# Splitting the weight tiles once and reading the parts back from HBM in a matmul kernel

### What does this kernel compute?

```python
# x (32, 128, 2048) f32
def layer0(x, session_ids, channel_counts, seq_lens, W_sess, b_sess, W2, b2):
    xm = x * cmask[:, :, None]
    h = jnp.einsum('bct,bch->bht', xm, W_sess[session_ids]) + b_sess[session_ids][:, :, None]
    h = jax.nn.gelu(h, approximate=False)
    out = jnp.einsum('bht,hs->bst', h, W2) + b2[None, :, None]
    return out * tmask[:, None, :]

def layer1(x, language_ids, W, Wr, A, B):            # W (2048, 2048), Wr (8, 2048), A (8, 16, 2048)
    base = jnp.einsum('btd,od->bto', x, W)
    logits = jnp.einsum('btd,ed->bte', x, Wr) + bias_of_language
    topw, topi = jax.lax.top_k(logits, 2)
    gates = jnp.sum(one_hot(topi, 8) * softmax(topw)[..., None], axis=-2)
    h = jnp.einsum('btd,erd->bter', x, A)
    return base + 2.0 * jnp.einsum('bter,bte,eor->bto', h, gates, B)

x = x + layer0(x, itok_B_0_7, _lenS, itok_B_2182_4065, ...)
x = x + layer1(x, itok_B_0_7, ...)
```

### Which lines change?

RAW_SLOTS goes from 10 to 4 and SPLIT_SLOTS from 4 to 8. w_hi and w_lo become two halves of one tile, w_split. In group 0 the units are loaded and split as before, and SyncE also stores each pair of parts to a tensor in HBM, split_kept. From group 1 on SyncE loads head and rest of a unit in one transfer (512 KB at 512 columns) into the slot of the ring, as soon as the unit eight before it is used; ScalarE and VectorE have no weight work there, and TensorE waits for the load. Group 0 comes out of the engines' loops as code of its own (on SyncE group 1 too). Loads of x are issued at unit 13 of the pass before, stores and loads of bt at other places of the order.

```diff
@@ -47,8 +47,8 @@
 LOAD = 2
-RAW_SLOTS = 10
-SPLIT_SLOTS = 4
+RAW_SLOTS = 4
+SPLIT_SLOTS = 8
 AHEAD = 3
@@ -75,8 +75,7 @@
         w_raw = sb("w_raw", [P, RAW_SLOTS, CHUNK])
-        w_hi = sb("w_hi", [P, SPLIT_SLOTS, CHUNK], F32R)
-        w_lo = sb("w_lo", [P, SPLIT_SLOTS, CHUNK], F32R)
+        w_split = sb("w_split", [P, SPLIT_SLOTS, 2, CHUNK], F32R)
         bt_raw = sb("bt_raw", [P, CHUNK])
@@ -117,6 +116,9 @@
+        split_kept = nc.dram_tensor("split_kept", (UNITS, P, 2, CHUNK), F32, kind="Internal").ap()
+        w_hi, w_lo = w_split[:, :, 0, :], w_split[:, :, 1, :]
         first_rows = [rows[:, 0], rows[:, 1], x1t[:, 2], x1t[:, 3]]
@@ -187,9 +191,13 @@
+        def stores_of_slot(v):
+            return v // SPLIT_SLOTS + 1
         def loads_of_slot(g, v):
-            return (UNITS // RAW_SLOTS) * g + v // RAW_SLOTS + 1
+            return (UNITS // SPLIT_SLOTS) * (g - 1) + v // SPLIT_SLOTS + 1
@@ -284,9 +292,23 @@
-                c, k, slot = v // KT % PASSES, v % KT // LOAD, v % RAW_SLOTS
+                c, k, slot = v // KT, v % KT // LOAD, v % RAW_SLOTS
                 source = w_side[k] if c == 0 else w_end[k] if c == PASSES - 1 else w_mid[c - 1, k]
                 sp.dma_start(w_raw[:, slot:slot + LOAD, 0:width(v)], source).then_inc(w_loaded[v % RAW_SLOTS // LOAD], DMA)
+            def store_split(v):
+                sp.dma_start(split_kept[v, :, :, 0:width(v)], w_split[:, v % SPLIT_SLOTS, :, 0:width(v)].bitcast(F32)
+                             ).then_inc(split_stored[v % SPLIT_SLOTS], DMA)
+            def load_split(g, v):
+                slot = v % SPLIT_SLOTS
+                if isinstance(g, int) and g == 1:
+                    sp.wait_ge(split_stored[slot], DMA * stores_of_slot(v))
+                sp.wait_ge(w_used, USED0 + unit_no(g, v) - SPLIT_SLOTS + 1)
+                sp.dma_start(w_split[:, slot, :, 0:width(v)].bitcast(F32), split_kept[v, :, :, 0:width(v)]
+                             ).then_inc(split_loaded[slot], DMA)
@@ -302,24 +324,45 @@
                                  staged[:, b, :]).then_inc(stored[b], DMA)
-            def steps(first_g, start, end):
-                for v in range(start, end):
-                    g, c, u = first_g + v // UNITS, v // KT % PASSES, v % KT
-                    last = isinstance(g, int) and g == GROUPS - 1
-                    if u == 0 and c < GROUP and not last:
-                        next_sample(g, c)
-                    if v % LOAD == LOAD - 1 and not (last and v % UNITS + RAW_SLOTS >= UNITS):
-                        sp.wait_ge(w_lo_ready, unit_no(g, v % UNITS) + 1)
-                        load_w(v + 1 - LOAD + RAW_SLOTS)
-                    if u == 4 and c > 1:
-                        store(g, c - 1)
-                    if u == 4 and c == 0 and v >= UNITS:
-                        store(g - 1, PASSES - 1)
-                    for e in bt_splits(c, u - 2):
-                        if not last or e + 1 < CHUNKS:
-                            sp.wait_ge(bt_lo_ready, CHUNKS * g + e + 1)
-                            load_bt((e + 1) % CHUNKS)
+            def first_group():
+                for v in range(AHEAD, UNITS + AHEAD):
+                    if v < UNITS:
+                        sp.wait_ge(w_lo_ready, v + 1)
+                        store_split(v)
+                        if v % LOAD == LOAD - 1 and v + 1 - LOAD + RAW_SLOTS < UNITS:
+                            load_w(v + 1 - LOAD + RAW_SLOTS)
+                    n = v - AHEAD
+                    if n + SPLIT_SLOTS >= UNITS:
+                        load_split(1, n + SPLIT_SLOTS - UNITS)
+                    others(0, n // KT, n % KT)
+            def others(g, c, u):
+                last = isinstance(g, int) and g == GROUPS - 1
+                if u == 13 and c + 1 < GROUP and not last:
+                    next_sample(g, c + 1)
+                if u == 13 and c + 1 == PASSES and not (isinstance(g, int) and g >= GROUPS - 2):
+                    next_sample(g + 1, 0)
+                if u == 2 and c > 1:
+                    store(g, c - 1)
+                if u == 2 and c == 0 and not (isinstance(g, int) and g == 0):
+                    store(g - 1, PASSES - 1)
+                for e in bt_splits(c, u):
+                    if not last or e + 1 < CHUNKS:
+                        sp.wait_ge(bt_lo_ready, CHUNKS * g + e + 1)
+                        load_bt((e + 1) % CHUNKS)
+            def steps(g):
+                last = isinstance(g, int) and g == GROUPS - 1
+                for n in range(UNITS):
+                    v = n + SPLIT_SLOTS
+                    if v < UNITS:
+                        load_split(g, v)
+                    elif not last:
+                        load_split(g + 1, v - UNITS)
+                    others(g, n // KT, n % KT)
             for b in range(GROUP):
@@ -345,11 +388,18 @@
             sp.sem_inc(x1t_ready, GROUP * CHUNKS)
-            steps(0, 0, KT)
-            with sp.Fori(0, GROUPS - 2) as g:
-                steps(g, KT, UNITS + KT)
-            steps(GROUPS - 2, KT, UNITS + KT)
-            steps(GROUPS - 1, KT, UNITS)
+            for v in range(AHEAD):
+                sp.wait_ge(w_lo_ready, v + 1)
+                store_split(v)
+                if v % LOAD == LOAD - 1:
+                    load_w(v + 1 - LOAD + RAW_SLOTS)
+            next_sample(0, 0)
+            first_group()
+            steps(1)
+            with sp.Fori(2, GROUPS - 2) as g:
+                steps(g)
+            steps(GROUPS - 2)
+            steps(GROUPS - 1)
             store(GROUPS - 1, PASSES - 1)
@@ -439,13 +489,14 @@
-            def weight_heads(g, v):
+            def weight_heads(v):
                 if is_diagonal(v):
-                    sc.wait_ge(diag_ready, diag_no(g, v) + 1)
+                    sc.wait_ge(diag_ready, diag_no(v) + 1)
                 else:
-                    sc.wait_ge(w_loaded[v % RAW_SLOTS // LOAD], DMA * loads_of_slot(g, v))
-                if not (isinstance(g, int) and unit_no(g, v) < SPLIT_SLOTS):
-                    sc.wait_ge(w_used, USED0 + unit_no(g, v) - SPLIT_SLOTS + 1)
+                    sc.wait_ge(w_loaded[v % RAW_SLOTS // LOAD], DMA * (v // RAW_SLOTS + 1))
+                if v >= SPLIT_SLOTS:
+                    sc.wait_ge(w_used, USED0 + v - SPLIT_SLOTS + 1)
+                    sc.wait_ge(split_stored[v % SPLIT_SLOTS], DMA * stores_of_slot(v - SPLIT_SLOTS))
                 nc.scalar.copy(w_hi[:, v % SPLIT_SLOTS, 0:width(v)], w_raw[:, v % RAW_SLOTS, 0:width(v)]
@@ -469,15 +520,15 @@
-            def group(g, last):
+            def group(g, first=False, last=False):
                 for c in range(PASSES):
...
                             evict(g, c)
-                        if not last or v < UNITS:
-                            weight_heads(g, v)
+                        if first and v < UNITS:
+                            weight_heads(v)
                         if not last and s % 4 == 0 and 0 <= s < SLOTS:
@@ -568,15 +620,15 @@
-            def add_identity(g, v):
+            def add_identity(v):
...
                 piece = w_raw[:, v % RAW_SLOTS, at:at + P]
-                ve.wait_ge(w_loaded[v % RAW_SLOTS // LOAD], DMA * loads_of_slot(g, v))
+                ve.wait_ge(w_loaded[v % RAW_SLOTS // LOAD], DMA * (v // RAW_SLOTS + 1))
                 nc.vector.tensor_tensor(piece, piece, ident[:], ALU.add).then_inc(diag_ready, 1)
-            def weight_rests(g, v):
-                ve.wait_ge(w_hi_ready, unit_no(g, v) + 1)
+            def weight_rests(v):
+                ve.wait_ge(w_hi_ready, v + 1)
                 rest(w_lo[:, v % SPLIT_SLOTS, 0:width(v)], w_raw[:, v % RAW_SLOTS, 0:width(v)],
@@ -643,17 +695,17 @@
-            def group(g, last):
+            def group(g, first=False, last=False):
                 for c in range(PASSES):
...
                             ve.wait_ge(gate_step, GATE_STEPS * g + 1)
-                        if is_diagonal(v + 1) and not (last and v + 1 >= UNITS):
-                            add_identity(g, v + 1)
-                        if not last or v < UNITS:
-                            weight_rests(g, v)
+                        if first and v + 1 < UNITS and is_diagonal(v + 1):
+                            add_identity(v + 1)
+                        if first and v < UNITS:
+                            weight_rests(v)
                         if not last and 0 <= s < SLOTS:
@@ -774,10 +827,14 @@
-            def units(g, c, tiles):
+            def units(g, c, tiles, first):
                 for u in tiles:
-                    pe.wait_ge(w_lo_ready, unit_no(g, c * KT + u) + 1)
+                    v = c * KT + u
+                    if first:
+                        pe.wait_ge(w_lo_ready, v + 1)
+                    else:
+                        pe.wait_ge(split_loaded[v % SPLIT_SLOTS], DMA * loads_of_slot(g, v))
                 for b in range(GROUP):
```

(29 more changed lines are left out.)

### What does the profiler show before the change?

The page is one execution under the profiler, slowest core; times in us unless marked ns, Lnnn a source line. Parts: engine busy times, 40 slices in busy tenths (PEclk is TensorE's granted clock), DMA queues, the critical chain, the costliest instruction groups (busy, mean ns, idle before and its releaser), DMA issues.

```text
span 2075.0 us, 31229 instructions
## 1 busy us (share of the span) xinstructions
PE 1998.4 (96%) x9696; PEld 1710.8 (82%) x9696; DVE 1523.5 (73%) x3438; ACT 918.0 (44%) x1618; POOL 476.8 (23%) x346
## 2 busy tenths in 40 slices
PE   6899998999989999899998999989999999999999
PEld 4688888888888888888888888888888988889888
DVE  8887787877769777697776977759778687784222
ACT  6644444444444444444444444444444544443222
POOL 5321123211132121322123212232122322121000
PEclk9999999999999999999999999999999999999999
DMA  3133324333243332433324333243332433324332
GB/s 139 60 110 127 115 67 133 110 124 116 67 137 110 120 115 69 140 110 120 110 66 139 110 128 102 71 145 111 115 105 75 157 109 100 105 81 140 116 106 72
DMA packets 96782, 225.37 MB, mean 109 GB/s; under 512 B 9426, under 2 KB 46418, under 8 KB 93522
## 3 DMA queue, kind: packets, MB, share of 16 engines
q1 hardware_dynamic: 96594, 223.07, 33.2%
HBM read 189.48 MB, written 33.55 MB: 107 GB/s over the span
## 4 chain that ended last, share of the span: by engine, by line
PE 87%; DVE 7%; issue 3%; ACT 1%; POOL 0%; DMA 0%; SPq 0%; POOLq 0%; ACTq 0%; DVEq 0%
PE main_ps L734 24%; PE main_ps L736 24%; PE main_ps L735 24%; PE hidden_ps L735 3%; PE hidden_ps L734 3%; DVE x1t L593 3%; PE hidden_ps L736 3%; PE delta_ps L735 2%; PE delta_ps L734 2%; PE delta_ps L736 2%; DVE w_lo L534 2%; DVE masked L568 1%; DVE act_lo L534 1%; DVE x1t_lo L534 1%; DVE act_hi L556 1%
## 5 line engine op out<-in xcount | busy, mean ns | idle before, releaser
L734 PE MATMUL main_ps<-w_hi,x1t_hi 128*128 128x512 f32 (+2 forms) x2560 | 927.9, 362 | 45.4 <-DVE w_lo L534 37.2
L736 PE MATMUL main_ps<-w_hi,x1t_lo 128*128 128x512 f32 (+2 forms) x2560 | 927.2, 362 | 0.0
L735 PE MATMUL main_ps<-w_lo,x1t_hi 128*128 128x512 f32 (+2 forms) x2560 | 925.3, 361 | 0.0
L534 DVE TENSOR_TENSOR w_lo<-w_raw,w_hi 128x512 fp32r<-128x512 f32 (+2 forms) x641 | 474.1, 742 | 430.3 <-ACT w_hi L449 424.6
L449 ACT CAST w_hi<-w_raw 128x512 fp32r<-128x512 f32 (+2 forms) x640 | 356.3, 559 | 943.1 <-PE main_ps L736 830.3
L734 PEld LDWEIGHTS main_ps<-w_hi,x1t_hi 128*128 128x128 f32 x2560 | 489.8, 191 | 116.4 <-DVE w_lo L534 31.5
L593 DVE STREAM_TRANSPOSE x1t<-rows 32x128 f32<-32x128 f32 x1792 | 541.4, 302 | 24.8
L735 PEld LDWEIGHTS main_ps<-w_lo,x1t_hi 128*128 128x128 f32 x2560 | 489.7, 191 | 65.0
L736 PEld LDWEIGHTS main_ps<-w_hi,x1t_lo 128*128 128x128 f32 x2560 | 489.4, 191 | 60.3
L370 POOL TENSOR_TENSOR x_lo<-rows,x_hi 128x512 fp32r<-128x512 f32 x120 | 175.7, 1464 | 774.6 <-ACT x_hi L420 774.6
L377 POOL TENSOR_TENSOR rows<-rows,masked 128x512 f32<-128x512 f32 x120 | 174.3, 1452 | 537.6 <-DVE masked L568 537.6
(11 more groups left out here) (74 smaller groups left out, 1247.7 us busy)
## 6 DMA issues: line engine op xcount, KB each, us to landing
w_raw<-w_mid SPq DMA_DIRECT2D x192, 512.0 KB, 3.3
out<-staged SPq DMA_DIRECT2D x128, 256.0 KB, 4.5
w_raw<-w_side SPq DMA_DIRECT2D x64, 392.0 KB, 3.7
rows<-x SPq DMA_DIRECT2D x22, 1024.0 KB, 6.6
w_raw<-w_end SPq DMA_DIRECT2D x64, 256.0 KB, 3.1
bt_raw<-bt SPq DMA_DIRECT2D x32, 256.0 KB, 2.6
rows<-x SPq DMA_DIRECT2D x8, 768.0 KB, 7.0
sess_raw<-sess SPq DMA_DIRECT2D x32, 129.0 KB, 6.4
```

Source lines behind the costliest of these rows:

```text
L534: return nc.vector.tensor_tensor(out_, whole, head.bitcast(F32), ALU.subtract)
L734: nc.tensor.matmul(out_, left_hi, right_hi, start=start, stop=False)
L735: nc.tensor.matmul(out_, left_hi, right_lo, start=False, stop=False)
L736: return nc.tensor.matmul(out_, left_lo, right_hi, start=False, stop=stop)
```

### How long did it take before?

| | kernel before |
|---|---|
| time, median of 3 | 2076.94 us |
| span of the profiled execution | 2075.0 us |
| PE (TensorE matmul) busy | 1998.4 us, 96% |
| PEld (weight load) busy | 1710.8 us, 82% |
| DVE (VectorE) busy | 1523.5 us, 73% |
| ACT (ScalarE) busy | 918.0 us, 44% |
| POOL (GpSimd) busy | 476.8 us, 23% |
| chain that ended last, by engine | PE 87%, DVE 7%, issue 3%, ACT 1%, DMA 0% |
| moved by DMA | 225.37 MB, mean 109 GB/s; queue share 33.2% of 16 engines |
| loads of a pair of w_mid units | 192 of 512 KB, median 3.3 us to landing |
| waits of PE on x1t_lo from DVE after 400 us | 7.8 us in 2, longest 4.2 us |

### What did the forecast say?

The prediction took PE (TensorE) to bound the kernel, busy 1998.4 of 2075.0 us with 87% of the chain of waits. It summed 2077 - 42 + 9 + 10 = 2054 us, stated as 2053 us, range 2030 to 2080.

### What happened to the run time?

Run time went down by 1.8%.

The changed kernel takes 2038.4 us (median of 4, 2037.17 to 2039.66) against 2075.68 us of the kernel before beside it: ratio 0.982, 95% interval 0.9806 to 0.9834. The profiled executions differ by the same 37.2 us (2075.0 and 2037.8 us).

The account below looks back on a forecast made before the run.

Parts of the forecast that it names:

- the wait for w_lo and the dips of the clock: Narrow last pass at group boundaries: 31.0 us of waits after 400 us go, with clock dips about 42 us saved.
- the backlog of the traffic and the waits on x1t_lo: Later groups' narrow passes: doubled weight traffic, mostly hidden by eight slots, and waits on x1t_lo cost 9 us in all.
- the first group loses 10 us to its stores: First group's last pass: 39 us of transfer in 24 us of PE, partly hidden by the ring; 10 us lost once.
- The strongest way to a slower time: Doubled traffic in one queue: weights late every boundary, 5 us each, first group loses 25 us; about 2110 us; slower 0.15.

### Why was the prediction right, and where it was off?

What sets the gain. The main cause is that PE no longer waits, in the narrow last pass of each group, for weight parts that stand in VectorE's queue behind the work on the next group's x1. After 385 us these waits took 23.2 us in the kernel before (3.8 us in five passes, 4.2 us in one), and none of them is left. PE's whole idle time in the main product after 385 us falls from 39.2 us to 14.3 us, and TensorE's granted clock falls less often, which shortens PE's busy time. Two runs show the cause. With VectorE's rests of the narrow last pass cut to two columns and nothing else changed, the kernel before took 2040.05 us, about as fast as the changed one (2038.4), and these waits fell to 1.4 us a pass. With the same amount of work put back on VectorE and ScalarE in the changed kernel, but on tiles that nobody reads, it took 2042.3 us.

The step that the wait for w_lo and the dips of the clock are worth 42 us: right in the main place and nearly in the sum, and partly wrong in what it counted. Of the 31.0 us of waits for rests after 400 us, 7.8 us were none. They are a gap before the first product of a group, behind the return of TensorE's group loop, where the rest of that unit had been ready for some 5 us (at 845.91 us, for a product that starts at 850.66 us). At the five returns after 385 us that both kernels have, it took 15.6 us before (7.8 us of it put down to x1t_lo) and takes 14.3 us now. For the clock, the working gives 1.3 us a dip (7 matmuls at 9/50 us), not 1.5. From the end of group 1's first pass to that of group 7's PE's busy time fell by 12.2 us (1482.0 to 1469.8) where about 11 was counted for the run. The mean granted clock tells of less: from 0.989 over 2075.0 us to 0.993 over 2037.8 us, which is 22.8 us of missing clock against 14.3 us (span times the share missing), 8.5 us. The dips became fewer and did not vanish: behind each of the five gaps a stretch at the lower level, 1.2 GHz, follows.

The step that the backlog of the traffic and the waits on x1t_lo cost 9 us: the net of the six later boundaries was forecast as 42 less 9, 33 us, and was 37.0 us. The size was fair and the source another. Late reloads took nothing. What PE still idles is the gap at the return of the group loop, 14.3 us, 3.9 us of it put down to x1t_lo, and it was in the kernel before already. The traffic does cost: with half the reload bytes the changed kernel took 2027.05 us, the five gaps 9.2 us, and the clock fell behind two of them. How the bytes lengthen the gap is not shown, and they are not all: the kernel before, which moved 225 MB to the changed kernel's 386 MB, has gaps as long.

The step that the first group loses 10 us to its stores: this one failed; it is most of the 15 us between forecast and measurement. The changed kernel was 4.2 us late when the first pass of group 0 ended, and 0.2 us early one group later, with all the stores in between: group 0 took 250.6 us instead of 255.0. The sum took 280 GB/s as the ceiling for the transfers of the last pass, and let PE stand for a part of them. Windows of the changed kernel around the end of group 0:

```profile
330.00:340.00 10.00, 6.93 (x43) 6.53 (x43) 9.37 (x24) 4.54 (x10) 3.52 (x4) 0.83 0.67 225
340.00:350.00 10.00, 10.00 (x66) 10.00 (x66) 3.77 (x3) 5.57 (x10) 6.38 (x7) 1.00 1.02 370
350.00:360.00 10.00, 10.00 (x57) 9.73 (x56) 4.04 (x5) 2.40 (x4) 3.94 (x4) 1.00 1.05 383
```

The DMA engines moved 370 and 383 GB/s while PE was busy all the time: the backlog was worked off behind the ring of eight. The waits for rests in this narrow pass are as before (3.7 us, and 3.8 us); what fell away is the gap of 2.5 us before the first product of group 1, as TensorE's code has no return there any more.

The strongest way to a slower time, reloads late at every boundary and about 2110 us: as worded its terms, 5 us at six boundaries and 25 us on top of 2077 us, give some 2130 us. This did not come: PE waited for no reload after group 0. With four slots in the changed kernel PE waited 12.9 us for reloads in 16 places, and it took 2058.2 us: half of the gain was lost, none of it turned into a loss.

What stays open. One more slot in the kernel before (five slots, look-ahead 4) took 2062.5 us, so more slots without a reload would have given part of the gain; how far by reserve isn't clear, as the waits for rests inside the narrow passes fell only from 23.2 us to 20.7 us. How much eight slots would give with enough raw slots isn't known: with eight slots and only four raw ones it took 2104.3 us, because ScalarE then waited for the raw loads and came late to the evictions. About 3.5 us of what half the bytes saved lie ahead of the end of group 0's first pass (126.9 us against 130.4), where both kernels run the same code. 2.5 us of them are PE's busy time for the same 462 matmuls; why isn't known. What makes the gap behind a return is open too.

### What carries over to other kernels?

Where an engine that is 73% busy on average feeds the one that sets the time, look at the stretch in which its queue has no gap: there the consumer's next input stands behind work that is not urgent. Taking the weight rests out of that queue for that stretch alone (2040.05 us) was worth as much as removing them from seven of the eight groups (2038.4 us); moving the less urgent work instead was not tried. Doubling the traffic cost some 11 us here, and PE never waited for a transfer; the same reload with half the slots kept half of the gain. Look at a ring against the shortest unit of work that drains it (1.5 us here), not the average one: with four slots at least 12 of the 16 waits for reloads fell in the narrow pass. And check a wait by place: the releaser that a profile names may have been done long before, and then the gap outlives the work that it seemed to wait for.

### What did the runs show of the hardware that was not expected?

At the boundaries where TensorE's instruction stream returns to the head of the group loop PE idles 2.3 to 3.0 us at four of five, with nothing that the trace shows it to wait for (at the fifth 3.9 us, put down to x1t_lo). At the two boundaries in straight code it does not idle there: 10.00 of 10 us busy from 340 to 350 us, and 48.00 of 48 from 1812 to 1860 us. The kernel before has such a gap at all six returns of its loop, 2.5 to 4.2 us, and none at its one boundary in straight code, where the first product of group 7 starts at 1870.60 us. With the narrow rests cut to two columns it is 2.3 to 2.9 us at six of six. With five slots it is missing at two of six returns, to which TensorE came at the lower level. Timeline of PE in the changed kernel, the first main product behind a return:

```profile
840.61 0.44 PE L787 MATMUL main_ps<-w_split,x1t_hi 128*128 128x392 f32 x1 [2.59 <-issue]
841.06 0.43 PE L789 MATMUL main_ps<-w_split,x1t_lo 128*128 128x392 f32 x1
841.94 0.53 PE L789 MATMUL main_ps<-w_split,x1t_lo 128*128 128x392 f32 x1
842.92 0.53 PE L789 MATMUL main_ps<-w_split,x1t_lo 128*128 128x392 f32 x1
```

PE's last matmul before it ended at 838.02 us, and the four evictions of the pass before at 838.64 us, so at least 2 us are nobody's; then matmuls of 392 columns follow one another at 0.98 us for three, where at full clock three take about 0.53 us. With half the reload bytes the five gaps are 1.56 to 1.99 us. That fits a fetch of instructions, but no run isolates it. The Trainium skill, Runtime: NRT & Kernel Launch, section Instruction fetch mechanics, says that the sequencer fetches its instructions by a DMA queue of its own, that the cost of crossing a block is mostly hidden, and that a taken branch to a target that isn't held forces a fetch before execution can go on. The gaps at returns, and none in straight code, agree with that.

VectorE can stand still beside GpSimd until GpSimd's operation ends. In the kernel with the narrow rests cut, a rest of two columns takes 0.15 us alone and 1.05 us here, and it ends at 832.66 us, GpSimd's operation at 832.65 us:

```profile
831.61 1.05 DVE L534 TENSOR_TENSOR w_lo<-w_raw,w_hi 128x2 fp32r<-128x2 f32 x1 [0.67 <-ACT w_hi L449]
...
831.35 1.30 POOL L383 TENSOR_TENSOR x1t_lo<-x1t,x1t_hi 128x512 fp32r<-128x512 f32 x1 [3.76 <-ACT x1t_hi L454]
```

DMA reached 383 GB/s of loads and stores together in a stretch of 10 us, with PE, the other engines and their SBUF accesses running on. The share of 1.05 there is more than there can be, so the rate is good to some per cent. The Trainium skill, DMA: Bandwidth & Descriptors, section Specifications, has about 358 GB/s as the limit of HBM for one core; the same page, section Bandwidth, calls that each core's part when both cores of a pair stream, and has 425 GB/s for one alone. This kernel runs on one core, and the stretches of 370 and 383 GB/s agree with that.
